# Adjacency strips of a two-layer graph kernel: 48 of 56 built in layer 0, 8 in layer 1

## What was changed

The number of passes falls from 7 to 4 in both layers, and a pass of layer 0 holds 28 rows and 48 septs, not 16 and 24. So layer 0 does its 112 rows beside 192 septs (48 strips; before 168 septs, 42 strips), and `fast_path(1)` does 32 rows beside 32 septs (before 56 and 56). `R1`, the first row of `last_rows`, becomes 32, so that stage has 80 rows.

```diff
-LOOPS = 7
+LOOPS = 4
 RB = 4
 HT = JT // 2
 SPG = 4
-G0 = 42
+G0 = 48
 R1 = (GROUPS - G0) * SPG
...
         def fast_path(l):
-            rows_it, sept_it = ((16, 24), (8, 8))[l]
+            rows_it, sept_it = ((28, 48), (8, 8))[l]
             sept0, slot0 = ((0, 0), (G0 * SPG, G0 + 1))[l]
```

## What the kernel has to compute

```python
def hetsann_conv(feat, src, dst, etype, edge_weight, W, Al, Ar, heads, out_dim, n_nodes, ...):
    h = typed_linear(feat[src], W, etype)
    h_l = typed_linear(h, Al, etype).reshape(-1, heads, out_dim).sum(-1)
    h_r = typed_linear(h, Ar, etype).reshape(-1, heads, out_dim).sum(-1)
    att = sigmoid(leaky_relu(h_l + h_r, 0.2)) * edge_weight[:, None]
    agg = segment_sum(h3.transpose(0, 2, 1) * att[:, None, :], dst, n_nodes)   # h3: h by heads
    ...
# network 0: two such layers, then x = layernorm(x + network0(x))
# network 1, with row = src and col = dst:
Wh = h @ W + b
sim = dot(Wh[row], Wh[col]) / (|Wh[row]| * |Wh[col]|)
base = adj_v * softplus(deg_coeff[0] * deg_v + deg_coeff[1]) * (row != col)
prop_pos = segment_sum((base * relu(sim))[:, None] * Wh[col], row)
prop_neg = segment_sum((base * -relu(-sim))[:, None] * Wh[col], row)
out = scale * (coeff[0] * prop_pos + coeff[1] * prop_neg + coeff[2] * Wh)
# x = layernorm(x + out)
```

## Baseline

| what | value |
|---|---|
| time, median of 3 runs | 4614.43 us (4612.69 to 4618.04) |
| the profiled execution's span | 4619.6 us |
| busy: PE / DVE / ACT / POOL | 3172.9 / 3106.5 / 1595.1 / 3216.3 us |
| gathers of `fast_path` (L834) | x2352, first start 152.6 us, last start 3263.0 us |
| gathers of `last_rows` (L1173) | x784, first start 3296.1 us, last start 4295.5 us |
| mean granted TensorE clock | 0.857 |

### Profiler output for the unedited kernel

How to read it: one execution, slowest core, us unless ns; L and a number is a source line. 1 busy time by engine, 2 the same in 40 slices (tenths; PEclk the granted TensorE clock), 3 DMA queues, 4 the chain that set the end, 5 groups by cost and what they waited for, 6 DMA issues and landing times. The chain is left out here.

```text
span 4619.6 us, 63969 instructions
## 1 busy us (share of the span) xinstructions
PE 3172.9 (69%) x16327; PEld 1886.6 (41%) x16327; DVE 3106.5 (67%) x5197; ACT 1595.1 (35%) x3323; POOL 3216.3 (70%) x3214
## 2 busy tenths in 40 slices
PE   4577677767776777776555656555467878777897
PEld 3344445544454444544344434444232323323232
DVE  6776777767777677775545555555367877777787
ACT  3422323223232232323512112122244545555543
POOL 0577777777777777776377777777576777777464
PEclk7898988888888888888778777787689999999998
DMA  2333333333333333333322222222345656555675
GB/s 64 122 93 90 98 89 95 96 90 98 89 98 92 92 96 90 99 94 90 109 66 79 66 70 76 66 77 72 98 129 148 174 158 169 163 158 162 164 209 160
DMA packets 355351, 502.09 MB, mean 109 GB/s; under 512 B 93175, under 2 KB 215032, under 8 KB 354857
## 3 DMA queue, kind: packets, MB, share of 16 engines
q1 hardware_dynamic: 251737, 394.52, 26.2%
q0 software_dynamic: 100352, 102.96, 11.9%
q10 hardware_dynamic: 2896, 0.59, 0.1%
HBM read 290.63 MB, written 207.16 MB: 108 GB/s over the span
## 5 line engine op out<-in xcount | busy, mean ns | idle before, releaser
L834 POOL DMA_INDIRECT frows<-messages,fidx x2352 | 2292.8, 975 | 829.9 <-issue 669.6
L914 PE MATMUL fps_b<-hot_key,hot_lo 128*128 128x343 f32 x3136 | 1245.6, 504 | 415.9 <-PEq L70 409.7
L973 DVE TENSOR_TENSOR strip<-strip,fps_b 128x343 f32 x1568 | 788.9, 503 | 547.5 <-DVEq L70 532.5
L849 ACT ACTIVATE turned<-fps_t 128x512 f32<-128x512 f32 (+1 forms) x754 | 431.9, 573 | 1762.3 <-ACTq L70 1757.6
L904 PE MATMUL fps_sum<-hot,frows 128*64 128x80 f32 x4704 | 547.1, 300 | 599.9 <-PEq L70 599.9
L1173 POOL DMA_INDIRECT lrows<-messages,lidx x784 | 744.6, 950 | 287.9 <-issue 221.6
L914 PEld LDWEIGHTS fps_b<-hot_key,hot_lo 128*128 128x128 f32 x3136 | 542.5, 207 | 745.1 <-issue 697.6
L904 PEld LDWEIGHTS fps_sum<-hot,frows 128*64 128x64 f32 x4704 | 518.5, 193 | 692.3 <-issue 692.3
L943 DVE TENSOR_SCALAR hot_key<-iota_f,edge 128x343 f32<-128x343 f32 x1574 | 753.6, 479 | 0.2
L1362 ACT ACTIVATE pos<-l_c,coeff 128x896 f32<-128x896 f32 x392 | 394.6, 1007 | 550.1 <-PE l_c L1234 549.0
L1234 PE MATMUL l_c<-unit_t,unit_g 64*128 64x448 f32 x1568 | 428.0, 621 | 121.0 <-DVE acc L1162 74.3
(11 more groups left out here) (196 smaller groups left out, 1908.3 us busy)
## 6 DMA issues: line engine op xcount, KB each, us to landing
adj<-turned SPq DMA_DIRECT2D x696, 256.0 KB
edge<-adj SPq DMA_DIRECT2D x294, 448.0 KB
adj_x<-adj SPq DMA_DIRECT2D x98, 448.0 KB
frows<-messages,fidx POOLq DMA_INDIRECT x2352, 2.4
messages<-msg SPq DMA_DIRECT2D x14, 1120.0 KB, 4.6
lrows<-messages,lidx POOLq DMA_INDIRECT x784
adj<-turned SPq DMA_DIRECT2D x58, 64.0 KB
wh_g<-wh_rows SPq DMA_DIRECT2D x56, 32.0 KB, 2.0
```

The costliest lines, as they stand in the source:

```text
L834: pool.indirect_dma_start(rows[:, q, k, :], None, tab_l[l].ap(), bass.IndirectOffsetOnAxis(ap=idx[:, q, k:k + 1], axis=0)).then_inc(s_got[ ...
L849: act.activation(turned[j][:, 0:(b - a) * P], ps_t[j][:, 0:(b - a) * P], ACT.Copy).then_inc(s_t_free, 1)
L914: pe.matmul(ps_b[n % KB][:, 0:NT * TWIN], hot_lo[:, s % 2, k, :], hot_key[:, n % KB, :], start=True, stop=True).then_inc(s_b, 1)
L973: dve.tensor_tensor(part, part, ps_b[n % KB][:, 0:NT * TWIN].rearrange("p (h w) -> p h w", w=TWIN), ALU.add).then_inc(v, 1)
```

## A guess before measuring

The prediction took POOL's gathers to bound all three row stages, with DVE overtaking in layer 0 after the change. 4614 + 45 (layer 0) - 10 (moved rows of layer 1) = 4649 us, 8 in 10 between 4608 and 4725.

## On the chip

The edit cost 3.0% of the run time.

The changed kernel takes 4756.21 us (median of 4 runs, 4754.53 to 4761.78); the kernel before, in the runs beside it, 4613.82 us. The ratio is 1.0304, 95% interval 1.029 to 1.0317: 142 us slower. The profiled execution spans 4759.1 us, against 4619.6.

What follows compares the result with a forecast made beforehand.

Steps and rivals of the forecast that it cites:

- the discount: Layer 0: shrinking queue waits ahead of the strip additions and fewer pass ends cut 19.2 us per row to 18.4, +45 us.
- three ends of a loop's pass fewer: Layer 0: three fewer pass ends help too, part of the cut to 18.4 us per row; no size of its own.
- The headroom: Layer 0 before the change: DVE waits for gathers only 0.5 us a row, so it needs 17.5 of POOL's 18.0 us.
- the uncut 134 us: Layer 0: at 8.0 us a sept DVE needs 19.2 us per row, overtaking POOL by 1.2 us, over 112 rows.
- The rows moved in layer 1: 24 rows from fast_path(1) to last_rows: 425 us removed, 419 added; with the start's gain, about -10 us.
- a crowded start: Start of last_rows: layer norms crowding it spread out; of about 20 us lost there, perhaps 5 comes back.
- the dense tail would not shrink: End of last_rows: chunks' needs count edge rows, so the last chunks open as few rows before the end as before.
- The rival: Layer 0: queue waits shrink until DVE hides the added septs, POOL stays bound at 18.0 us; 4602 us (faster: 0.13).

## Looking back

### Why the prediction was wrong

The forecast was 4649 us, between 4608 and 4725; measured were 4756 us. The direction and the place were right, and the size of one term was not.

**The main cause.** In layer 0 the kernel now builds 12 adjacency tiles beside each row of 14 gathers, not 10.5. At 12 tiles VectorE's work plus the row sum that it waits behind takes 19.3 us a row, while GpSimd's gathers had set 18.0. Layer 0 grew by 142.9 us, of a total difference of 139.5 us between the two traces. VectorE was busy for 14.4 us of a row in place of 12.8, and its idle time fell only from 5.2 to 4.9. With 10 tiles a row and otherwise the same long body (28 rows a pass), layer 0 ended 10 us before that of the old kernel; so the tiles cost the time, not the code.

**The step that failed: the discount.** The prediction read the slack from VectorE's waits for gathers, 0.5 us a row, worked out 8.0 us for a sept (seven tiles) and 19.2 us for a row, 134 us in all, and then cut this to 18.4 us a row and +45 us. Its grounds were that the waits in VectorE's queue ahead of the strip additions (368.0 us), behind TensorE's sum of each gathered row, would shrink, TensorE having a higher clock when it is busier, and that three ends of a loop's pass fewer would help. The second was right and small: VectorE's wait at the pass ends fell from 25.6 to 13.0 us. The first did not come: the queue waits went from 3.3 us a row (368.0 / 111.2) to 3.4 (382.2 / 111.0). The granted clock did rise in the window, from 0.87 to 0.90, but not where VectorE waits, in the row sums. Their instructions took 288 ns on average in the old kernel and 287 in the new one; this is the old kernel's row, 160 to 2160 us:

```profile
L904 PE MATMUL fps_sum<-hot,frows 128*64 128x80 f32 x3108 | 338.4, 288 | 253.9 <-PEq L70 253.9
```

A row sum starts just after TensorE has stood waiting for the weighted row. Taken over the row sums alone the granted clock was 0.68 in both kernels: in one row of the changed kernel TensorE idled for 3.12 us and then took 3.58 us for the sum, at a clock of 0.56; in the row before it idled for 1.72 us and took 2.12, at 1.00. Sums of over 3.4 us made up 57 of 111 before and 56 of 110 after. With half of each row sum left out the kernel took 4633.96 us, 122 less, which shows that this wait was part of the row and not slack.

**The headroom.** That VectorE needed 17.5 of the 18.0 us in the old kernel was right: with half of the gathers of layer 0 left out the old kernel fell to 4556.66 us and a row to 17.36 us. The same in the changed kernel gave 4704.58 us and 18.88 us a row. The change adds 0.214 septs to a row, so by these two a sept costs (18.88 - 17.36) / 0.214 = 7.1 us; with all gathers, (19.28 - 17.46) / 0.214 = 8.5, where 17.46 is the old row without its 0.52 us of gather waits. The prediction's 8.0, taken from the difference between layer 0 and layer 1, lies between them. That the uncut 134 us would have been off by only 9 is in part luck, for it had no term for the gathers slowing VectorE: half of them gone took 0.1 us off VectorE's row in the old kernel (17.46 to 17.36) and 0.4 in the new one.

**Contention.** It was seen from both sides. In layer 0 of the changed kernel VectorE's multiplication of a row by the edge weights ended while a gather was under way 89 times, and these gathers took 1.54 us on average, against 0.96 for all others; in the old kernel it was 99 times and 1.30 us. One of VectorE's one-hot keys took 0.57 us on average when a gather ended during it and 0.45 otherwise. With the multiplication left out the kernel fell by 176 us to 4580.54, although that instruction had been busy for only 121; in that run TensorE also stood for a shorter time ahead of the row sums and ran them at a higher clock (0.84 over the sums alone), so the contention's own share is not known. The Trainium skill states in "GPSIMD Engine Reference", section 1, that GpSimd's SBUF interfaces are shared with VectorE, with contention where a VectorE instruction has two SBUF inputs; the multiplication is one with two SBUF inputs, and the trace agrees: 2.09 us for the gather beside it, 0.95 for those before and after it. That the interface is the reason was not tested by itself.

**The rows moved in layer 1.** -10 us was predicted from 425 us removed and 419 added, and from 5 us out of a crowded start. Measured: -425.6 and +402.5, with 7.3 us more behind the last gather and 1.8 between the stages, -14.0 in all; alone on the old layer 0, this part took the kernel to 4602.31 us, 14.7 less. Two small misses met in this: the added rows took 11 us less than forecast (402.5, not 419 - 5), and the 9.1 us behind them and between the stages had no term. That the dense tail would not shrink was right. What a chunk of nodes needs is counted in rows, the last chunks open as few rows before the end as before, and the added rows ran beside little other work (VectorE 110 us busy in 300).

**The other side.** The rival, TensorE's waits shrinking until GpSimd stays the bound, did not come about; it needed the step that failed. Nor is GpSimd's own 18.0 us a row fixed: with the multiplication left out it took 17.74 us for the same 14 gathers.

**Left open.** The stretch from the end of layer 0 to the first gather of layer 1 grew by 9.9 us (63.9 to 73.8). It does not go with the body of layer 0: with the old body it was 63.9 and 65.0 us, and 70.7 with half of the gathers; with the long body 63.9 with half of the gathers, and 71.6 to 73.8 in the others (with half of the gathers counted up to the filling of the row buffers that these runs add). Nothing run here tells what decides it. Nor is it known what puts about half of the row sums at the lower clock; the idle time just ahead does not settle it, as sums of 2.12 us followed 1.5 to 3.5 us of idling and sums of over 3.4 us followed 0.8 to 3.9.

### What to carry to other kernels

Where an engine waits once in every iteration for another, ask whether the wait is slack or a link of a chain. Here TensorE waited for VectorE, and VectorE then for TensorE, so their times added, and more work beside them did not make the wait shrink (368.0 us, then 382.2). A stage whose bound has 0.5 us to spare per row cannot take 1.5 more tiles of 1 us each. A stretch that is bound by rows gains nothing from having less other work beside them. Ask for the clock where the wait is, not for the mean of the stage. And don't take a discount off an extrapolation between two stages with the same code when no row shows where it would come from.

### What the runs showed of the hardware

- A gather instruction of GpSimd takes 0.94 us at its shortest and up to 2.19 us when VectorE's multiplication of two SBUF operands (128x896, 1.08 us) runs beside it. Gathers that ended before the multiplication did took 0.96 us on average, as those away from it; those during which it ended took 1.54. POOL's and DVE's instructions in the changed kernel, from its timeline:

```profile
1199.65 0.95 POOL L834 DMA_INDIRECT frows<-messages,fidx  x1 [0.30 <-issue]
1200.90 2.09 POOL L834 DMA_INDIRECT frows<-messages,fidx  x1 [0.30 <-issue]
1201.00 1.08 DVE L987 TENSOR_TENSOR frows<-frows,edge 128x896 f32<-128x896 f32 x1
1203.30 0.95 POOL L834 DMA_INDIRECT frows<-messages,fidx  x1 [0.30 <-issue]
```

- It works the other way too, weakly: VectorE's one-hot key (128x343, one tensor input from SBUF) took 489 ns on average with 14 gathers a row, and 468 with 7. Keys during which a gather ended took 0.57 us on average (395 of 1204 keys of the changed kernel, 160 to 2100 us), all others 0.45.
- The same 28 instructions of a row sum took 2.12 us in one row and 3.58 in another of the same stage, after TensorE had stood 1.72 and 3.12 us, at a granted clock of 1.00 and 0.56. The stage's granted clock rose from 0.87 to 0.90 and the instruction's mean stayed at 287 to 288 ns. With TensorE's wait ahead of the sums cut from 240.7 to 137.3 us it fell to 256 ns.
